# Routed experts by token halves, with the next layer's queries spread over two stages

### Which function is being tuned?

```python
# layer 0: 32 heads with axial rotation, then 2 of 16 experts and a shared one
x = x + attn0(layernorm(x), ctx) @ Wout + bout
combine = zeros(T, 16).at[topk_indices].add(topk_weights)
h1 = einsum('th,ehi->tei', xn, w_up)              # every token, every expert
a = relu2(h1) * combine[:, :, None]
x = x + einsum('tei,eih->th', a, w_down) + relu2(xn @ shared_up) @ shared_down
# layer 1: 16 heads of 16, queries and keys normalised within each head
q = _ln((layernorm(x) @ Wq + bq) per head, qn_w, qn_b)
x = x + softmax(q @ k.T * SCALE) @ v @ Wo + bo    # and a part for the last 16 context rows
# layer 1: 4 of 60 experts (rows gathered by expert) and a gated shared one
x = x + sum_j w_j * (silu(xn @ w1_j) * (xn @ w3_j)) @ w2_j + gate * shared(xn)
```

### Which lines change?

Five things:

- Layer 0's 32 units run as all sixteen experts on the first half of the tokens, then all sixteen on the second. Every expert is loaded twice, into one of four slots.
- The first half's queries (tiles 0 to 3) are made by steps between units 16 and 29.
- The second half's (tiles 4 to 7) are made by steps before and among the first eight pairs of scores, whose last writes go out at the second unit of the main loop. `prep_q1`, which made all eight tiles first, is gone.
- Layer 1's shared and routed experts are in one block: three row transposes go before the shared expert's last outputs, the register with the number of further blocks is read behind a semaphore instead of a block's end, and the routed part takes its buffers from tiles of the router.
- The eight pieces of the row table are placed elsewhere between the shared expert's matmuls, and the row fetches start one unit earlier.

```diff
-            for g in range(1, NG):
-                for j in range(2):
-                    e = 2 * g + j
-                    sp.wait_ge(e_down_ps, 8 * (e - 1))
-                    load_expert_l0(sp, m, io, e, j)
...
+            for n in range(UNITS0 - WSLOTS):
+                sp.wait_ge(e_down_ps, 4 * (n + 1))
+                load_expert_l0(sp, m, io, (n + WSLOTS) % E0, n % WSLOTS)
+                if n % 3 == 2 and n // 3 < PAIRS:
+                    load_weights(sp, m, io, n // 3 * 2)
+                if n in KEYS_WRITTEN:
+                    written(KEYS_WRITTEN.index(n))
+            for s in Q_SPLITS[0:2]:
+                written(s)
...
+            def queries(n):                       # TensorE
+                if n in (20, 21):
+                    p = n - 20
+                    pe.wait_ge(rest_ready, p + 3)
+                    pe.wait_ge(qh_xn, 2 * p + 2)
...
+                if n in (21, 22):
+                    p = n - 21
+                    pe.wait_ge(qh_copied, p + 1)
+                    for t in (2 * p, 2 * p + 1):
+                        ins = matmul_tile(nc, ps[:, 6 + p, t % 2 * D:(t % 2 + 1) * D], m.xT, t, m.qw)
+                    ins.then_inc(qh_ps, 1)
+                if n == 27:
+                    pe.wait_ge(qh_scaled, 1)
+                    for s in Q_SPLITS[0:2]:
+                        split1_tensor(nc, pe, m, m.q_tm, s, qh_scaled).then_inc(split_ps, 1)
+
+            routed_hidden(0)
+            for n in range(UNITS0):
+                if n + 1 < UNITS0:
+                    routed_hidden(n + 1)
+                routed_outputs(n)
+                keys(n)
+                queries(n)
...
+            def queries(n):                       # VectorE
+                if n == 16:
+                    dve.wait_ge(e_added, 4 * E0)
+                    for i in range(TILES):
+                        ins = v.bn_stats(m.bn[:, i, :], m.xs[:, i, :])
+                    link(ins)
+                    half_spread(nc, chain, m, 0, root_in)
+                if n == 18:
+                    rsqrt_finish(nc, dve, chain, half_roots(m, 0), root_out, 2)
+                if n in (18, 19):
+                    for i in (2 * (n - 18), 2 * (n - 18) + 1):
+                        normed_tile(nc, m, i, qh_xn)
...
```

In the attention, `late` is an object of the new class `LateQueries`, given for layer 1 only. Its methods hold the same operations as the steps above, for tiles 4 to 7:

```diff
             for n in range(AHEAD * UP):           # TensorE
+                if late is not None and 1 <= n <= 2:
+                    late.tensor_turned(pe, n - 1)
                 scores(n, 0)
                 scores(n, 1)
+                if late is not None and 1 <= n <= 2:
+                    late.tensor_projected(pe, n - 1)
                 if n == UP:
+                    if late is not None:
+                        pe.wait_ge(late.cent, 2)
                     transposed_maxima(0)
+                if late is not None and n == UP:
+                    pe.wait_ge(negT_ready, 1)
+                    for k in range(2):
+                        late.tensor_split(pe, k)
+            if late is not None:
+                pe.wait_ge(late.rest_ready, 2)
...
+            if late is not None:                  # VectorE
+                late.vector_norm(dve, chain)
             for n in range(AHEAD * UP):
                 maxima(n)
+                if late is not None:
+                    if n in (1, 2):
+                        late.vector_biased(dve, n - 1)
+                    if n in (2, 3):
+                        late.vector_summed(dve, n - 2)
+                    if n == UP - 1:
+                        late.vector_spread(dve, chain)
+                    if n == UP + 1:
+                        for k in range(2):
+                            late.vector_rest(dve, k)
                 if n % UP == UP - 1:
                     negated(n // UP)
+                if late is not None and n == UP - 1:
+                    late.vector_scaled(dve, chain)
...
-                        prep_q1(nc, m, io, block, stage)
-                        attention(nc, m, L1, io, block, io["L1_xattn_Wo"], io["L1_xattn_bo"], m.vb_T)
+                        load_first_units(nc, m, io, block)
+                        attention(nc, m, L1, io, block, io["L1_xattn_Wo"], io["L1_xattn_bo"], m.vb_T,
+                                  LateQueries(nc, m, stage))
```

The second layer's experts:

```diff
-MASK_UNIT, TABLE_UNIT = 0, 3
+MASK_UNIT = 0
+TABLE_INSIDE, TABLE_BEHIND, TABLE_AFTER = {6: 0, 7: 2, 8: 5}, {7: 3, 8: 6}, {4: 1, 5: 4, 6: 7}
...
-FETCH_UNIT, FETCH_AT = UNITS - 3, (0, 2, 5, FETCH)
+FETCH_UNIT, FETCH_AT = UNITS - 4, (0, 2, 4, 6, FETCH)
...
     def all_rounds(eng, run, settled=lambda last: None):

+        eng.wait_ge(m.over_ready, 1)
         blocks = eng.value_load(m.over[0:1, 0:1], min_val=0, max_val=OVER)
         run(0, E1)
...
             if first == 0:
                 for b in range(3):
                     turn_x(b)
+                m.last_outputs()
+                pe.wait_ge(m.shared_read, UNITS)
             gate_up(first)
...
-            route_shared_l1(nc, m, io)
-            routed_l1(nc, m, io, out)
+            with nc.Block() as block:
+                route_shared_l1(nc, m, io, block, scope)
+                routed_l1(nc, m, io, block, scope, out)
```

More of the change, by code:

```diff
@@ L815, in transposed_tile @@
                 ins.then_inc(at_ready, 1)
-            maxima_rows(0)
+            if late is not None:
+                late.scalar_root(act)
+                for p in range(2):
+                    late.scalar_copied(act, p)
+                for p in range(2):
+                    late.scalar_squared(act, p)
+                late.scalar_head_root(act)
+            maxima_rows(0)
+            if late is not None:
+                for k in range(2):
+                    act.wait_ge(m.part_dma[lay.name][2 + k], 16 * WRITES)
+                    late.scalar_high(act, k)
+                for k in range(2):
+                    late.scalar_mid(act, k)
             for n in range(PAIRS + TURN_LAG + 1):
@@ L949, in _, with routed_hidden @@
                 values(n)
[L951 to L954, removed]
+            def routed_hidden(n):
+                pe.wait_ge(m.f0_loaded[n % WSLOTS], 32 * (n // WSLOTS + 1))
+                if n < 2:
                     pe.wait_ge(relu_done, 2 * SH0)
@@ L1036, in _ @@
             add_half(1)
[L1038 to L1047, removed]
+            for n in range(UNITS0):
+                pool.wait_ge(e_relu_done, n + 1)
+                if n >= 2:
+                    pool.wait_ge(e_down_ps, 4 * (n - 1))
+                nc.gpsimd.tensor_tensor(ehid[:, n % 2, :], erelu[:, n % 2, :], erelu[:, n % 2, :], ALU.mult
+                                        ).then_inc(e_hid_done, 1)
         @block.scalar
@@ L1114, in keys @@
                     mid(n - 19)
[L1116 to L1125, removed]
+            def queries(n):
+                if n == 18:
+                    act.wait_ge(root_in, 2)
+                    y, t = half_roots(m, 0)[1], half_roots(m, 0)[3]
+                    nc.scalar.activation(y, t, ACT.Sqrt).then_inc(root_out, 1)
+                if n in (21, 22):
+                    p = n - 21
+                    act.wait_ge(qh_turned, p + 1)
+                    for t in (2 * p, 2 * p + 1):
+                        ins = nc.scalar.copy(m.xT[:, :, t * P:(t + 1) * P], ps[:, 6 + p, t % 2 * D:(t % 2 + 1) * D
+                                                                              ].rearrange("p (c t) -> p c t", c=KD))
+                    ins.then_inc(qh_copied, 1)
+                if n in (23, 24):
+                    p = n - 23
+                    act.wait_ge(qh_cent, p + 1)
+                    if p:
+                        act.wait_ge(qh_summed, p)
+                    nc.scalar.activation(sq[:], m.q_tm[:, 2 * p:2 * p + 2, :], ACT.Square).then_inc(qh_squared, 1)
+                if n == 26:
+                    act.wait_ge(hroot_in, 2)
+                    nc.scalar.activation(hwork[:, 1, 0:HH], hwork[:, 3, 0:HH], ACT.Sqrt).then_inc(hroot_out, 1)
+                if n == 28:
+                    for s in Q_SPLITS[0:2]:
+                        high(s)
+                if n == 29:
+                    for s in Q_SPLITS[0:2]:
+                        mid(s)
+            for n in range(UNITS0):
+                act.wait_ge(e_up_ps, n + 1)
+                if n >= 2:
+                    act.wait_ge(e_hid_done, n - 1)
+                nc.scalar.activation(erelu[:, n % 2, :], m.ps[:, n % 2, :], ACT.Relu).then_inc(e_relu_done, 1)
+                keys(n)
+                queries(n)
         @block.vector
@@ L1224, in body @@
[L1224 to L1233, removed]
@@ new lines, in _ @@
+            for n in range(UNITS0):
+                half, e = n // E0, n % E0
+                for t in range(4):
+                    i = 4 * half + t
+                    dve.wait_ge(e_down_ps, 4 * n + t + 1)
+                    v.scalar_tensor_tensor(m.xs[:, i, :], m.ps[:, 2 + t, 0:D], m.comb[:, i, e:e + 1], m.xs[:, i, :],
+                                           ALU.mult, ALU.add).then_inc(e_added, 1)
```

(201 more changed lines are left out.)

1042 lines of the change are left out of this document (437 added, 605 removed).

### What did one profiled run look like?

One profiled execution on the slowest core, in us unless ns is written; L12 is line 12 of the kernel. 1 busy time (PEld: TensorE's weight loads), 2 busy tenths in 40 slices (PEclk: granted clock), 3 DMA queues, 4 the chain that ended last, 5 costly groups with the idle time before them and its releaser, 6 DMA issues. The chain is left out here.

```text
span 852.1 us, 12036 instructions
## 1 busy us (share of the span) xinstructions
PE 703.0 (83%) x3794; PEld 450.5 (53%) x3794; DVE 439.9 (52%) x1183; ACT 322.4 (38%) x669; POOL 296.3 (35%) x449
## 2 busy tenths in 40 slices
PE   1758888877999999955998969999699898887960
PEld 1533444445667666643554636566466576565640
DVE  4667888644135577577765445885122223222215
ACT  1325878753322233113466743221332333232320
POOL 4430111112342232210032321224466666666660
PEclk9986999995999999975699986999799999999975
DMA  3283222005002436337022009901198999882336
GB/s 104 69 285 93 58 58 58 3 1 133 0 13 76 133 95 198 114 77 221 23 77 76 3 15 346 244 17 32 35 288 258 263 269 265 252 242 80 87 95 247
DMA packets 104212, 106.65 MB, mean 125 GB/s; under 512 B 10759, under 2 KB 97960, under 8 KB 104144
## 3 DMA queue, kind: packets, MB, share of 16 engines
q1 hardware_dynamic: 94128, 82.09, 33.2%
q0 software_dynamic: 7808, 20.05, 8.2%
q10 hardware_dynamic: 2208, 3.67, 1.2%
HBM read 78.27 MB, written 27.36 MB: 124 GB/s over the span
## 5 line engine op out<-in xcount | busy, mean ns | idle before, releaser
L721 DVE TENSOR_REDUCE l_mx<-ps 128x2 f32<-128x512 f32 (+2 forms) x256 | 125.3, 549 | 44.7 <-PE ps L593 44.4
L793 ACT ACTIVATE l_prob<-ps 128x1024 f32<-128x1024 f32 x96 | 98.4, 1026 | 31.0 <-PE ps L623 30.8
L1943 POOL DMA_INDIRECT y_rows<-f_yb,row x72 | 71.2, 989 | 61.9 <-DVE f_yb L2072 40.9
L1230 DVE SCALAR_TENSOR_TENSOR xs<-ps,comb,xs 128x256 f32<-128x256 f32 x128 | 56.0, 482 | 69.0 <-PE ps L970 68.9
L593 PE MATMUL ps<-l_ks,l_qs 48*128 48x256 bf16 (+1 forms) x384 | 74.3, 310 | 19.5 <-DVE l_mx L721 9.8
L1604 POOL DMA_INDIRECT xg<-x_rows,row x80 | 78.7, 984 | 26.3 <-issue 24.5
L2058 DVE TENSOR_TENSOR f_hid<-f_act_g,ps 128x176 f32<-128x176 f32 x72 | 24.3, 337 | 117.4 <-ACT f_act_g L2033 51.7
L638 PE MATMUL ps<-l_prob,v 128*9 128x256 f32 (+1 forms) x768 | 72.2, 397 | 1.1 <-ACT l_prob L793 1.1
L2072 DVE TENSOR_SCALAR f_yb<-ps,row_w 128x256 f32<-128x256 f32 x72 | 34.7, 483 | 59.7 <-PE ps L2000 38.3
L1044 POOL TENSOR_TENSOR r_ehid<-r_erelu 128x512 f32<-128x512 f32 x32 | 34.6, 1082 | 81.5 <-ACT r_erelu L1122 81.5
L959 PE MATMUL ps<-xT,f_up 128*128 128x512 f32 x128 | 60.3, 595 | 1.6 <-DMA f_down<-in_L_down 1.6
(11 more groups left out here) (254 smaller groups left out, 1243.7 us busy)
## 6 DMA issues: line engine op xcount, KB each, us to landing
ew<-in_L_w SPq DMA_DIRECT2D x18, 704.0 KB
ew13b<-in_L_w SPq DMA_DIRECT2D x12, 704.0 KB
ew<-in_L_w SPq DMA_DIRECT2D x18, 352.0 KB
ew2b<-in_L_w SPq DMA_DIRECT2D x12, 352.0 KB
ew13b<-in_L_w SPq DMA_DIRECT2D x12, 352.0 KB
x_rows<-xn SPq DMA_DIRECT2D x4, 1024.0 KB, 9.7
l_k_stacks<-part SPq DMA_DIRECT2D x8, 384.0 KB, 3.2
l_ks<-l_k_stacks SPq DMA_DIRECT2D x32, 96.0 KB, 2.3
```

The lines of the kernel that those rows point to most:

```text
L721: ins = nc.vector.reduce_max(mx[:, u % 2, :, s, head], one[:, :, lo:hi], AX_X)
L793: nc.scalar.activation(prob[:, n % PROBS, :, :, :].rearrange("p h k q -> p (h k q)"), ps[:, 2 + 2 * (n % 2):4 + 2 * (n % 2), :].rearrange( ...
L1230: nc.vector.scalar_tensor_tensor(m.xs[:, i, :], m.ps[:, 2 + t, 0:D], m.comb[:, i, 2 * g + k // 2:2 * g + k // 2 + 1], m.xs[:, i, :], ALU.m ...
L1943: nc.gpsimd.indirect_dma_start(m.y_rows, bass.IndirectOffsetOnAxis(m.row[:, b:b + 1], 0), yb[:, b % YBUF, :], None).then_inc(y_sent[b % YB ...
```

### How long did it take before?

| | |
|---|---|
| time, median of three runs | 853.43 us (850.78 to 857.84) |
| the profiled execution | 853.92 us, span 852.1 us |
| busy over the span | PE 703.0 us (83%), DVE 439.9 (52%), ACT 322.4 (38%), POOL 296.3 (35%) |
| mean granted TensorE clock | 0.900 of full speed |
| DMA | 106.65 MB, mean 125 GB/s |

### What was predicted before the run?

TensorE was taken to bound layer 0's expert stage and VectorE the stretch behind it; 853.4 - 12.5 (20 saved, net of 7.6 added) - 5 gave 836, set at 838 us since queues seldom hide everything, between 829 and 849.

### What happened to the run time?

Change in run time: -2.3%.

The changed kernel takes 833.57 us (830.68 to 837.11, ten runs) against 853.85 us (849.9 to 857.84, ten runs): a ratio of 0.9768, interval 0.9742 to 0.9794, or about 20 us less. Its profiled execution has a span of 833.7 us, 18.4 us less than the one of before.

What follows compares the result with a forecast made beforehand.

Steps and rivals of the forecast that it cites:

- The price of the first half's queries in the expert stage: Layer 0's routed experts, where TensorE is full: four tiles add about 5.6 us and the split transposes 2.0, 7.6 in all.
- The order by halves and the second load: Layer 0's experts: loading every expert a second time goes into DMA busy for 0.43 of the time, taken as free.
- The stretch that remains: Last expert to main attention loop: 46.2 us fall to 26, VectorE's 24.5 plus 1.5 of waits, saving 20 us.
- Hiding the second half under the first scores: First scores: the second half's queries run under them, with VectorE the limit at about 11.9 plus 12.59 us, 24.5 us.
- The joined block: Layer 1's shared and routed experts: TensorE stands 6.30 us between them; 5 us come back, less the register load that stays.
- The way to the other side: Second half's sixteen expert units: in-order waits slip each about 1.5 us (24 us), kernel near 860 us; slower by over 1%: 0.06.

### Why was the prediction right?

The forecast was 838 us (829 to 849), the kernel takes 833.57. The main causes are two, and each was undone alone. With the queries made in one place again, and nothing else undone, the kernel took 841.76 us; with layer 1's experts in two blocks and the row table at its old places again it took 841.67 us. So the spread of the queries is worth about 7 us (9.1 in the traces), the joined block with its table about 8 us (9.1 in the traces). The new order of units makes its stage 2.5 us shorter in the trace. Point by point:

**The price of the first half's queries in the expert stage.** The forecast added 7.6 us there, since TensorE was full. Right in kind, too high: they cost 5.5 us (123.68 against 118.19 us without them). Two terms were too high. The eight split transposes were priced at 2.0 us from a row of 1.97 us, in which the granted clock was 0.50, that is 1.2 GHz. The expert stage runs at 1.00, that is 2.4 GHz, and there the same eight took 1.04 us (in the changed kernel, at 355.17 us). The Trainium skill ("TensorE: Matmul & The Clock Gate", Part 1) names the same two levels, 1.2 and 2.4 GHz; the ratio of these two rows, 1.9, agrees with it. The rows for the tiles, 0.38 and 1.13 us, already stood at 1.00, so the clock does not explain the rest: they overlap. The next tile began 1.27 us after the one that was counted as 1.51, and with that the four tiles and the split come to an estimated 6.1 us, against 5.5 measured.

**The order by halves and the second load.** The forecast took them as free. In their own stage they are: with them, but with the queries as before, it took 118.19 us against 120.74, and three waits for expert weights, 1.6 us, are gone. Why they are gone (four slots instead of two, or the order) no run separates.

**The stretch that remains.** This is the step that failed. Between the last expert and the main attention loop the forecast had VectorE as the limit from the start, 24.5 us of work and 1.5 us of waits, 26 us, so 20 us saved. It took 32.5 us and saved 14.1. VectorE's work was sized well (23.27 us), but it sat idle for 9.25: TensorE waits 9.03 us for the first stacks. In this wait VectorE norms the second half and then stands 4.03 us; another 2.6 us it waits for the second half's projections, which TensorE makes only behind the first scores. Before, the first half's round trip through DRAM ran beside the second half's steps, and only 1.7 us of it showed; moving the steps laid it open. Of the 9.03 us, 6.8 are the two first loads: with the six loads behind them held back they took 6.7, and the wait was still 8.9 us. The 2.2 us ahead of their issue, in which the writes end and the next block begins, no run took apart. With the six loads held back the DMA engines were nearly idle for the last 2 us before TensorE started (a share of 0.18). The Trainium skill ("DMA: Bandwidth & Descriptors", Anatomy of one DMA — SWDGE (gpsimd) path) gives a fixed cost of about 2 us, most of it completion, for a transfer that GpSimd issues. These loads are issued by SyncE, which that section does not price; the quiet end of this run is of the same size, and no run here splits it further.

**Hiding the second half under the first scores.** The forecast took this as the way the time is won. It is worth almost nothing: with the same steps put ahead of the scores, one after another, the kernel took 834.13 us, not apart from 833.57, and the stretch 34.5 us instead of 32.5 and 33.9 in two traces. The steps then fill the wait for DRAM, and the maxima follow. The gain of the stretch is that half of a serial chain was moved to where three engines have idle time and TensorE, the full one, pays only 5.5 us. Putting only TensorE's part of the steps ahead of the scores changed the stretch by 0.9 us: VectorE's first maxima then came 12.1 us behind the last expert instead of 9.7.

**The joined block.** The forecast counted 5 us of 6.3. It was 9.1. The block's end with the register load gives 6.3 us. The three row transposes, which no longer lie behind it, now fill a wait of 0.6 us for GpSimd; with the table at its old places the stretch was 7.1 us shorter than with two blocks. The new places of the table give the other 1.3 to 2.2 us, since a wait of 1.7 us for VectorE shrinks to 0.4; the forecast had left both waits out. A third question was whether the earlier start would be waited away behind GpSimd's gathers or DMA: the stretch to the last send took 222.4 us before, 222.0 after, 222.6 with two blocks. It was not.

**The way to the other side.** The forecast feared that steps between the units make engines wait in order, 1.5 us a unit. TensorE was busy for 123.51 of 123.68 us: no unit slipped.

Sum: +2.9 - 14.1 - 9.1 us against a forecast of +7.6 - 20 - 5. Three sizes were off by 4 to 6 us each and cancelled for the most part, which is luck: 20.3 us against 17.4, of which the other stretches of the two traces take back 1.9.

### What carries over to other kernels?

When part of a serial chain is moved into a stage that one engine fills, it costs little more than that engine's share (here 5.5 us, for 14.6 saved). Take the price from rows that stand at that stage's granted clock, and from start to start, not by adding rows that overlap. Before counting on the overlap of the rest, ask which transfer the moved steps used to hide: it becomes the new wait, and steps placed behind it in an engine's order do not run in it. And a block's end between two stages can lie in full on the path, as the 6.3 us here did, with a low clock behind it, so it is worth a term of its own in the sum.

### What did the runs show of the hardware?

The main loop of the second attention with the output and the router behind it, the same code in five of the variants, took 107.7 (experts of layer 1 in two blocks), 108.3, 108.8, 109.0, 109.8 and in the changed kernel 111.3 us. The routed stage of layer 1 took 220.8 to 223.5 us, and 225.2 us with the row table at its old places. So a difference of 2 us in one of these two stages of one trace is no reading, while the expert stage of layer 0 repeated within 0.02 us (123.66 to 123.68) and the two-block form of the shared stage within 0.2 (85.25 and 85.39).

In the run in which only the first loads were sent at first, TensorE stood from 369.25 to 378.12 us. Its granted clock was 1.00 up to 372 us, 0.57 over the next microsecond and 0.50 from 373 us on. Sixteen projection matmuls took 5.2 us with TensorE's part of the steps put ahead of the scores (mean clock 0.71) and 5.5 us with all the steps ahead of them (0.66), where sixteen at 1.00, between the experts, were busy for 3.8 us. Both followed a pause of 4.8 us and eight transposes.

Between the two expert blocks of layer 1 TensorE stood for 6.3 us in both kernels that have the border (6.34 and 6.32 us). The three row transposes behind it ran at a clock of 0.50 and the first eight routed matmuls at 0.59 and 0.57; without the border both ran at 1.00.
